# Moving six residual additions to GpSimd, with four buffers for normalised tiles and nine matmuls on constants, in the last part of a mixture-of-experts block

## What was changed

Nine matmuls of the identity with 512 columns of the constants are put ahead of TensorE's sums; they write the PSUM bank `ps_total[0]`, which nothing reads afterwards. The additions of tiles 0 to 5 move from VectorE to GpSimd, and VectorE keeps those of tiles 6 and 7. Normalised tiles have four buffers in place of two, so that ScalarE waits for the addition four tiles back, not two. The stores stay in order and wait for either engine's additions.

```diff
-        normed = [o_n[:], h_n[:, 0]]
+        normed = [o_n[:], h_n[:, 0], h_n[:, 1], xn]
+        BY_POOL = NT - 2
...
             for t in range(NT):
-                sp.wait_ge(S.f_out, t + 1)
+                sp.wait_ge(S.f_out, min(t + 1, BY_POOL))
+                if t >= BY_POOL:
+                    sp.wait_ge(S.f_last_out, t + 1 - BY_POOL)
                 sp.dma_start(groups[:, t * TT:(t + 1) * TT, :], xt[:, t * TT:(t + 1) * TT, :]).then_inc(S.stored, 16)
...
             pipeline(pool, TILES, 4, UNROLL, expert_slot, done=MIDDLE)
+
+            for t in range(BY_POOL):
+                pool.wait_ge(S.f_on, t + 1)
+                at = xt[:, t * TT:(t + 1) * TT, :]
+                nc.gpsimd.tensor_tensor(at, at, normed[t % 4], ALU.add).then_inc(S.f_out, 1)
...
-                wait(act, S.f_out, t - 1)
+                wait(act, S.f_out, t - 3)
                 for k in range(TT):
                     col = t % 2 * TT + k
-                    last = nc.scalar.activation(normed[t % 2][:, k, :], total(t)[:, k, :], ACT.Identity,
+                    last = nc.scalar.activation(normed[t % 4][:, k, :], total(t)[:, k, :], ACT.Identity,
                                                 bias=nm[:, col:col + 1], scale=rs[:, col:col + 1])
...
                 at = xt[:, t * TT:(t + 1) * TT, :]
-                vec_.tensor_tensor(at, at, normed[t % 2], ALU.add).then_inc(S.f_out, 1)
+                vec_.tensor_tensor(at, at, normed[t % 4], ALU.add).then_inc(S.f_last_out, 1)
...
             for q in range(NT // 2):
                 final_root(q, (lambda gap, q=q: final_stats(q + 1, gap)) if q + 1 < NT // 2 else nothing)
-                if q:
-                    final_add(2 * q - 2)
-                    final_add(2 * q - 1)
             t = NT - 1
             _, rs, nm = final_moments[t // 2 % 2]
             dve.wait_ge(S.f_rs, NT // 2)
-            dve.wait_ge(S.f_out, NT - 2)
+            dve.wait_ge(S.f_out, NT - 4)
             for k in range(TT):
                 col = t % 2 * TT + k
-                last = vec_.tensor_scalar(normed[t % 2][:, k, :], ps_total[t][:, k, :], rs[:, col:col + 1], nm[:, col:col + 1],
+                last = vec_.tensor_scalar(normed[t % 4][:, k, :], ps_total[t][:, k, :], rs[:, col:col + 1], nm[:, col:col + 1],
                                           ALU.mult, ALU.add)
             last.then_inc(S.f_on_last, 1)
             final_add(t - 1)
             dve.wait_ge(S.f_on_last, 1)
             at = xt[:, t * TT:(t + 1) * TT, :]
-            vec_.tensor_tensor(at, at, normed[t % 2], ALU.add).then_inc(S.f_out, 1)
+            vec_.tensor_tensor(at, at, normed[t % 4], ALU.add).then_inc(S.f_last_out, 1)
...
             pe.wait_ge(S.m_y, TILES)
+            for _ in range(9):
+                pe.matmul(ps_total[0], ident, con[:, C_ID:C_ID + TILE], start=True, stop=True)
             for t in range(1, NT):
                 pe.wait_ge(f_loaded[t], 16)
```

More of the change, by code:

```diff
@@ L297, in block_kernel @@
             m_xT m_xhi m_meta m_xlo m_gate_mm m_up_mm m_silu m_h m_hT m_h_out m_y_mm m_y m_dest
-            scatter_carried carried fixed f_first f_sum f_stat f_moments f_rs f_on f_on_last f_out stored""".split()
+            scatter_carried carried fixed f_first f_sum f_stat f_moments f_rs f_on f_on_last f_out f_last_out stored""".split()
         S = namedtuple("Semaphores", names)(*(sem(n) for n in names))
```

## The computation

```python
def _layernorm(x, axis=-1, eps=1e-05):
    m = jnp.mean(x, axis=axis, keepdims=True)
    v = jnp.var(x, axis=axis, keepdims=True)
    return (x - m) / jnp.sqrt(v + eps)
...
x = x + _layernorm(_L0_attn_ref(_layernorm(x), ...))
x = x + _layernorm(_L0_ffn_ref(_layernorm(x), gate_w, wg, wu, wd))   # the last line is the stage in question
```

## Baseline

| | us |
|---|---|
| median of 3 runs | 424.55 (423.70 to 424.68) |
| profiled execution, its own time | 423.25 |
| span in the profile | 421.4 |
| TensorE busy in the span | 329.3 |
| VectorE busy | 294.2 |
| ScalarE busy | 243.6 |
| GpSimd busy | 176.5 |
| last expert matmul ends | 386.2 |
| first matmul of the last part begins | 394.75 |

### Profiler output for the unedited kernel

The page is one execution under the profiler, slowest core; times in us unless marked ns, Lnnn a source line. Parts: engine busy times, 40 slices in busy tenths (PEclk is TensorE's granted clock), DMA queues, the critical chain, the costliest instruction groups (busy, mean ns, idle before and its releaser), DMA issues.

```text
span 421.4 us, 8047 instructions
## 1 busy us (share of the span) xinstructions
PE 329.3 (78%) x1977; PEld 270.4 (64%) x1977; DVE 294.2 (70%) x1128; ACT 243.6 (58%) x666; POOL 176.5 (42%) x245
## 2 busy tenths in 40 slices
PE   0667176757586878979899989998999999995570
PEld 0245163736384666968797878797888888884230
DVE  6899999999999888577766777746333333330396
ACT  3843437575757558465838676755665656663054
POOL 0000000066666438624784477478863443444000
PEclk9999586878777799999999999999999999998695
DMA  7622011021210114111111122213421111100945
GB/s 215 222 75 75 16 61 46 28 57 71 69 59 25 30 41 103 46 32 53 53 52 50 41 64 64 53 59 89 109 64 51 53 40 51 50 22 31 313 138 149
DMA packets 30108, 30.77 MB, mean 73 GB/s; under 512 B 4352, under 2 KB 24832, under 8 KB 30064
## 3 DMA queue, kind: packets, MB, share of 16 engines
q1 hardware_dynamic: 25744, 21.33, 18.1%
q0 software_dynamic: 4320, 8.92, 6.5%
HBM read 18.23 MB, written 12.01 MB: 72 GB/s over the span
## 4 chain that ended last, share of the span: by engine, by line
PE 54%; DVE 30%; issue 7%; ACT 5%; DMA 2%; POOL 0%; SPq 0%; DVEq 0%; POOLq 0%; ACTq 0%
PE ps L1387 20%; PE ps L1404 12%; PE ps L1394 6%; PE ps L1296 3%; DVE g L836 3%; DVE rot L816 3%; DVE stats L772 3%; PE ps L1482 2%; DVE front L1212 2%; PE ps L1320 2%; PE ps L1321 2%; PE ps L1307 2%; PE ps L1378 1%; PE ps L1337 1%; DMA w_hi<-results 1%
## 5 line engine op out<-in xcount | busy, mean ns | idle before, releaser
L414 POOL DMA_INDIRECT lists<-rows,slot_u x64 | 78.9, 1233 | 19.6 <-issue 19.4
L1404 PE MATMUL ps<-w_down,h_T 128*128 x568 | 75.2, 275 | 0.9 <-ACT y_out L622 0.9
L445 POOL DMA_INDIRECT results<-y_out,x_in x71 | 70.1, 988 | 12.8 <-POOL carrier L444 10.3
L1212 DVE TENSOR_TENSOR front<-ps,x_c 128x512 f32<-128x512 f32 x71 | 49.0, 690 | 37.9 <-PE ps L1387 33.6
L1404 PEld LDWEIGHTS ps<-w_down,h_T 128*128 128x128 f32 x568 | 69.0, 192 | 1.3 <-issue 1.3
L1387 PE MATMUL ps<-w_hi,pb_hi 128*128 x142 | 62.4, 439 | 4.9 <-DVE front L1212 4.9
L617 ACT ACTIVATE h_T<-ps 128x512 f32<-128x512 f32 x71 | 42.7, 601 | 32.3 <-PE ps L1394 32.1
L1206 DVE TENSOR_TENSOR pb_rows<-ps,pb_hi 128x128 fp32r<-128x128 f32 x71 | 20.4, 288 | 56.4 <-ACT pb_hi L607 56.4
L1387 PE MATMUL ps<-w_lo,pb_hi 128*128 x142 | 56.1, 395 | 0.0
L1387 PE MATMUL ps<-w_hi,pb_rows 128*128 x142 | 56.0, 394 | 0.0
L612 ACT ACTIVATE x_c<-ps 128x512 f32<-128x512 f32 x71 | 43.1, 607 | 21.4 <-PE ps L1387 21.3
(11 more groups left out here) (172 smaller groups left out, 646.1 us busy)
## 6 DMA issues: line engine op xcount, KB each, us to landing
x_in<-lists SPq DMA_DIRECT2D x71, 65.0 KB, 1.9
raw<-experts SPq DMA_DIRECT2D x8, 512.0 KB, 4.1
w_hi<-results SPq DMA_DIRECT2D x8, 512.0 KB, 7.2
w_down<-experts SPq DMA_DIRECT2D x8, 256.0 KB, 4.8
out<-xt SPq DMA_DIRECT2D x8, 256.0 KB, 2.5
results<-y_out,x_in POOLq DMA_INDIRECT x71, 2.3
lists<-rows,slot_u POOLq DMA_INDIRECT x64, 2.4
lists<-raw SPq DMA_DIRECT2D x8, 65.0 KB, 1.9
```

The costliest lines, as they stand in the source:

```text
L414: nc.gpsimd.indirect_dma_start(lists, bass.IndirectOffsetOnAxis(ap=slot_u[:, t.mod, j:j + 1], axis=0), rows[:, t.mod, j // TOPK, j % TOPK, ...
L445: nc.gpsimd.indirect_dma_start(results, bass.IndirectOffsetOnAxis(ap=x_in[:, t.mod, DEST:DEST + 1].bitcast(U32), axis=0), y_out[:, t.mod % ...
L1212: vec_.tensor_tensor(hidden[:, t.mod % 2, :], ps_gu(t, 1), silu[:, t.mod % 2, :], ALU.mult).then_inc(S.m_h, 1)
L1404: last = pe.matmul(ps_y, h_T[:, t.mod % 2, c * P:(c + 1) * P], w_down_cols[:, bass.ds(col + c * D, D)], start=(c == 0), stop=(c == IC - 1))
```

## Forecast, written ahead of the run

TensorE's sums bound the last part to about 405 us, VectorE alone from 407 us. Savings of 1.7 us (sums) and 2.4 and 1.2 us (additions), part coming back, give 3.6 us: 421.0 us, range 419.8 to 423.6.

## On the chip

Run time stayed within half a per cent, down by 0.34%.

The changed kernel takes 422.90 us (median of 10 runs, 422.29 to 423.55) against 424.72 us (10 runs, 423.30 to 425.37) for the kernel before. The medians are 1.8 us apart; the recorded ratio is 0.9966, 95% interval 0.9956 to 0.9977, and by it the change is about 1.4 us faster, where 3.6 us had been forecast.

What follows compares the result with a forecast made beforehand.

Steps and rivals of the forecast that it cites:

- The matmuls on constants keep TensorE's clock up through its wait: Ahead of TensorE's sums: nine matmuls fill 7.7 us of the idle 8.59 us; sums take 12.0 us, not 13.73, saving 1.7 us.
- Six additions leave VectorE: VectorE's last part: four leave ahead of the last statistics and root (2.4 us), two ahead of tile 7's normalisation (1.2 us).
- hides: GpSimd's additions in the last part: 1 to 1.6 us each estimated, and up to about 1.8 us each costs no time.
- ScalarE ends tile 6 near 413.4 us: Last part: ScalarE needs 1.5 us a tile; VectorE's two additions then end near 414.7 us, against 418.4 us before.
- The way to slower: GpSimd's additions take 3 us each, six end near 421.5 us, time 427.5 us; chance of slower 0.09.

## Looking back

### Why the prediction found the direction and missed the size

The change made the kernel 1.4 us faster (ratio 0.9966, interval 0.9956 to 0.9977); 3.6 us was forecast. The measured 422.90 us lies in the stated range, 419.8 to 423.6 us, by luck: it came of a gain on the sums and of a loss on the additions that the forecast did not have. The step that failed is the one that let GpSimd's additions run beside VectorE at no cost.

- *The matmuls on constants keep TensorE's clock up through its wait, so that the sums take 12.0 us in place of 13.73, worth 1.7 us.* Right, and 0.3 us too large. The granted clock was 1.00 over the first 3.5 us where it had been 0.57, and the sums took 12.28 us, 1.45 us less. With the matmuls alone the kernel took 422.23 us, ratio 0.9947 to before. That saving is the gain of the change. It may vary: in an execution without the matmuls the sums took 14.58 us, 2.30 us above 12.28.
- *Six additions leave VectorE and take 2.4 and 1.2 us out of its order, 0.60 us each.* They left, but the saving did not arrive, for the reason in the next point. From the end of the sums to the end of the last addition it took 9.90 us with the additions on VectorE and 10.93 us with them on GpSimd.
- *A GpSimd addition takes 1 to 1.6 us, and up to about 1.8 us each hides.* The duration was right, 1.26 to 1.29 us. "Hides" is the step that failed: the prediction treated the two engines as independent and put the cost of their running together at nothing. While GpSimd added, five small VectorE operations of 128x8, each with two inputs in SBUF and 0.13 to 0.17 us long by themselves, lasted 0.57 to 1.25 us and ended with GpSimd's addition. They are steps of the inverse root and its scale, on the path that ends last, and the holds cost 4.42 us together.
- *ScalarE ends tile 6 near 413.4 us and the last addition ends near 414.7 us*, which is 19.95 us behind the first sum. That timeline is what VectorE does when it is not held: 20.18 us with fills in place of the additions, 20.02 us with the root rewritten so that none of its operations has two inputs in SBUF. VectorE then waits 0.77 to 1.00 us for ScalarE's tile 6, as the forecast had it. With the change it was 23.21 us.
- *The way to slower: additions of 3 us each.* They were not that long. A loss came in another way, which the prediction did not name: short GpSimd operations that stop VectorE.

So the main cause of the missing 2 us is that VectorE's operations with two SBUF inputs stand still while GpSimd reads SBUF: 4.42 us held against 3.6 us of additions moved, and 0.17 us more of VectorE's wait for ScalarE ahead of its own additions. That makes 1.0 us lost, and the traces differ by 1.03 us between the whole change (23.21 us) and the matmuls alone (22.18 us). With the additions on GpSimd alone, and no matmuls, the kernel took 425.50 us, ratio 1.0017 (0.9997 to 1.0037): no gain. Taking the conflict away gave the forecast gain and a little more: 420.24 us with fills (ratio 0.9893), and 420.43 us with the additions kept and the root rewritten (ratio 0.9904, about 4.1 us under before).

The Trainium skill, "SBUF — State Buffer", section "Who interferes with whom", says that a VectorE instruction with two SBUF inputs contends with a GpSimd instruction that reads SBUF, and not with one that only writes it. The traces agree on both halves: the same 128x8 multiply took 1.11 us beside an addition and 0.15 us beside a fill. Taken into the prediction, that sentence would have made a hold of VectorE a rival to "hides".

### What to carry to other kernels

Before work moves from VectorE to GpSimd, look at what VectorE does in the same stretch: each of its operations with two inputs in SBUF can be held until a GpSimd operation that reads SBUF ends. Here a chain of small dependent operations paid for it, as a hold made an operation four to eight times as long. Either let VectorE's operands come one from SBUF and one from PSUM (420.43 us here, with the matmuls on constants), or leave the additions where they are (422.23 us, with the same matmuls). Filling a wait of TensorE with matmuls on constants was worth its few lines here because the sums behind it bounded the next engine.

### What the runs showed of the hardware

- Each of the five holds ends within 0.03 us of the end of GpSimd's addition in the profile (405.88 against 405.87 us, 407.27 against 407.25 us, and 415.65 against 415.63 us are three of them). Statistics that read PSUM passed beside an addition at their usual 0.28 to 0.29 us, for example at 409.98 us beside the addition from 409.96 to 411.22 us.
- The hold does not begin quite with the recorded start of an addition: a VectorE operation with two SBUF inputs that began 0.02 us behind that start passed in 0.14 us, and one that began 0.04 us behind was held for 1.25 us. The addition beside the one that passed took 1.29 us, and the same addition 1.26 us with the root's operands apart; whether that is the price of the pass is not shown.
- GpSimd's additions took 1.26 to 1.29 us with VectorE held, and 1.26 to 1.27 us with the root's operands apart, so the holds cost GpSimd next to nothing.
- Behind an idle stretch of TensorE of 8.6 to 8.7 us, the 28 matmuls took 1.45 us more in one execution and 2.30 us more in another, at a granted clock of 0.57 and 0.50 over the first 3.5 us (0.50 is the lower of the two levels, 1.2 GHz).
